# Kernel 2 stored as unnormalized exponentials and normalized in place after its reload, on GpSimd

## The chip, the cores and the metric

One Trainium2 chip, one core of it, one launch. The metric is device time of that launch in microseconds (us), lower is better. Five engines run from queues of their own and meet at semaphores: TensorE (PE), VectorE (DVE), ScalarE (ACT), GpSimd (POOL) and SyncE (SP), which issues nearly all of the transfers here.

## The reference, cut to what matters

A two-layer tower on 16 sequences of 256 tokens, width 256. The first layer's attention is a Nystrom attention with 16 heads of width 16 and 128 landmarks:

```python
Q_lm, K_lm = pairs of neighbouring tokens averaged
kernel_1 = softmax(Q @ K_lm.T)        # 256 x 128 per head
kernel_2 = softmax(Q_lm @ K_lm.T)     # 128 x 128 per head
kernel_3 = softmax(Q_lm @ K.T)        # 128 x 256 per head
X = (kernel_1 @ _iterative_inv(kernel_2)) @ (kernel_3 @ V)
# _iterative_inv: V0 = K.T / max(sum(K, axis=-2)); six rounds, each of four products
```

`max(sum(K))` is taken over all sequences and heads, so every kernel 2 must exist before the first inverse is scaled. That splits the work into two stages.

## The kernel before, in words

The program is hand-scheduled: each engine has its own list of instructions per stage, and semaphores tie them. The order in a list is the order in which an engine works; nothing is reordered.

1. A start (tokens, transforms, weights).
2. The **landmark stage** (lines 458 to 710), `for b in STEPS`, from -4 to 16, a software pipeline over the 16 sequences. In step b: PE projects sequence b+3 (`project_features` L372 for q and k, `project_tokens` L380 for v), forms the column sums of b-1 (L690), the logits of kernel 2 of b+1 (L672, read from `lmstk`) and transposes the normalized rows of b+4 (L364). ACT takes the exponentials of kernel 2 of b in two halves (L573, `expo`, double-buffered by the sequence's parity, with the row sums in `rsum`), copies q and k of b+3 (L395, L396) and the second part of b+2 (L588), and last copies yT of b+4 (L595), which lets PE project it in the next step. DVE takes the maxima of b (L608), the rest of b+2 (L622), then statistics, v of b+3 (L630), `cmax` (L635), the scaling y of b+4 (L357), the third part of b+2 (L642, which signals `parts_done`), and the reciprocal of the row sums of b (L648). POOL forms the landmark parts of b+2 (L535 to L545), the rstd of b+4 and then kernel 2 of b-1: four instructions of 128x512 elements, `k2 = expo * rinv` (L560), into a single buffer `k2`.
3. SP issues in step b, in this order: the loads of `lmstk` for b+1 (L428), the stores of the landmark parts of b+2 (L411), the stores of the token parts of b+2 (L416, they wait for `parts_done`), and the store of kernel 2 of b-1 (L511, 1 MB, it waits for the four of POOL). The last steps add repeats (L424) and the first loads of the next stage.
4. The **Nystrom stage** (lines 712 to 1122), 16 batches in a row. Kernel 2 of a sequence is loaded into `k2n` (L779) about 35 us before PE needs it. A batch has two halves of 8 heads and six rounds k in each. A round, over four units a: PE squares (L1058), ACT copies `e` (L857), POOL adds `ya` (L817, 128x32), DVE makes `gu` (L928, L931), PE takes the second product (L1081), ACT copies `ey` (L870), DVE corrects `ey` (L945), and PE squares again. In the second half, rounds 0 to 3 also hold the transposed logits of the next sequence (L995, L997) and their exponentials (L831, L834).
5. The second layer (from line 1124), which the change does not touch.

The heart of the old order, on ACT and on POOL:

```python
# ACT, before the first exponential of a half
act.wait_ge(max_done, 2 * b + f + 1)
if has(b - 2):
    act.wait_ge(k2_done, (b - 1) * CHUNK)
    act.wait_ge(col_ps, b - 1)
```

Of the kernel before, what the change touches and what calls it, by code (L numbers as in the profile page):

```python
# [19 lines left out]
F32 = mybir.dt.float32  # L20
BF16 = mybir.dt.bfloat16
I32 = mybir.dt.int32
ALU = mybir.AluOpType
# [3 lines left out]
P = 128  # L27
# [38 lines left out]
def build(nc, t):  # L66

    ctx = ExitStack()
    with ctx:
# [32 lines left out]
        minv = sb("minv", [P, 2])  # L102
        stats = sb("stats", [P, NT, 6])
# [353 lines left out]
        with ExitStack() as tmp:  # L457
# [9 lines left out]
            rinv = sb("rinv", [P, 2, H], F32, tmp)  # L467
            expo = [sb(f"expo{x}", [P, H, M], F32, tmp) for x in range(2)]
            k2 = sb("k2", [P, H, M], F32, tmp)
# [7 lines left out]
                     "rinv_done", "k2_done", "k2_stored", "col_ps", "col_done", "start_done", "last_step", "dmax_done",  # L477
# [4 lines left out]
             rinv_done, k2_done, k2_stored, col_ps, col_done, start_done, last_step, dmax_done,  # L482
             all_ps, repeated, ahead_loaded) = (sem("lm_" + n) for n in names)
            STEPS = range(-4, NB + 1)
            CHUNK = 4
# [5 lines left out]
            with nc.Block() as block:  # L491
                @block.sync
                def _(sp):
                    for b in STEPS:
# [14 lines left out]
                        if has(b - 1):  # L509
                            sp.wait_ge(k2_done, b * CHUNK)  # L510
                            sp.dma_start(k2_dram[b - 1], k2[:].rearrange("p h m -> p (h m)")).then_inc(k2_stored, 16)  # L511
# [11 lines left out]
                    sp.wait_ge(k2_stored, 16 * NB)  # L523
# [4 lines left out]
                def _(pool):  # L528
# [18 lines left out]
                    for b in STEPS:  # L547
# [50 lines left out]
                def _(dve):  # L598
# [13 lines left out]
                    for b in STEPS:  # L612
# [941 lines left out]
```

## Time and profile before

| | |
|---|---|
| runs | 1972.82 us median of 3 (1960.51, 1972.82, 1974.61) |
| profiled execution | 1967.17 us, its span 1965.0 us |
| PE busy | 1701.2 us, 87% of the span |
| DVE busy | 1278.5 us, 65% |
| ACT busy | 1071.4 us, 55% |
| POOL busy | 510.2 us, 26%; of it L560 71.0 us in 64 instructions |
| transfers | 187.18 MB, mean 95 GB/s |

The span is the time from the first to the last recorded instruction, and the profiled execution's own time is 2.2 us more. In the timeline views a row is start, duration, engine, line, operation, output and inputs, count, and in brackets how long the engine was idle before it and what released it. In a view of windows a row gives the busy time of each engine in that stretch, then TensorE's granted clock as a share of full speed, the share of time that the 16 DMA engines were busy, and GB/s.

### The profile page before, as it was taken

What the parts mean: (1) busy time and instruction counts of PE and PEld (TensorE: products, weight loads), DVE (VectorE), ACT (ScalarE), POOL (GpSimd) and SP (SyncE); (2) the same over time, 40 slices, a digit from 0 to 9 for tenths busy, and PEclk for the clock granted to TensorE, in tenths of its full rate; (3) what the DMA queues carried; (4) which work ended last, traced back from release to release, by engine and by line L of the source; (5) the groups of instructions that cost most, each with busy time, mean ns of one, the idle gap of its engine ahead of it and who ended that gap; (6) DMA issues with size and microseconds to landing.
All of it is one profiled execution on the core that took longest, in us unless ns stands there. A gap on an engine that the chain in (4) does not pass through costs nothing. (4 is left out here: it accounts for less than half of the span.)

```text
span 1965.0 us, 41371 instructions
## 1 busy us (share of the span) xinstructions
PE 1701.2 (87%) x15542; PEld 1525.0 (78%) x15542; DVE 1278.5 (65%) x3762; ACT 1071.4 (55%) x2686; POOL 510.2 (26%) x1077
## 2 busy tenths in 40 slices
PE   6777772389999999999999999999956898889886
PEld 5665562289999999999999999999954777677764
DVE  2357663366677667766776677667655677777764
ACT  1057774146665666566657665666632454445443
POOL 0059985012222222222222222222211111111110
PEclk7688886599999999999999999999977899999998
DMA  4047878133203320332033213311004244333440
GB/s 143 1 145 241 263 247 267 55 88 87 67 24 88 87 72 18 88 87 60 31 88 87 53 37 88 87 42 32 2 1 127 84 126 142 121 119 118 138 142 18
DMA packets 110261, 187.18 MB, mean 95 GB/s; under 512 B 14117, under 2 KB 88485, under 8 KB 102149
## 3 DMA queue, kind: packets, MB, share of 16 engines
q1 hardware_dynamic: 107758, 181.01, 31.3%
q10 hardware_dynamic: 2304, 3.54, 0.6%
q8 instruction: 122, 2.00, 0.4%
q14 instruction: 77, 0.63, 0.1%
HBM read 112.55 MB, written 84.54 MB: 100 GB/s over the span
## 5 line engine op out<-in xcount | busy, mean ns | idle before, releaser
L817 POOL TENSOR_TENSOR ya<-ey,e 128x32 f32<-128x32 f32 x768 | 256.0, 340 | 848.3 <-ACT e L857 843.1
L1058 PE MATMUL ps<-ey 128*128 128x144 f32 x3072 | 417.0, 289 | 3.0 <-DVE ey L945 2.7
L1081 PE MATMUL ps<-gu,e 128*128 128x144 f32 (+1 forms) x3072 | 408.6, 284 | 0.4 <-DVE gu L931 0.4
L857 ACT ACTIVATE e<-ps 128x288 f32<-128x288 f32 x768 | 296.3, 419 | 203.6 <-PE ps L1058 170.2
L1058 PEld LDWEIGHTS ps<-ey 128*128 128x128 f32 x3072 | 390.1, 191 | 13.4 <-DVE ey L945 13.0
L1081 PEld LDWEIGHTS ps<-gu,e 128*128 128x128 f32 x3072 | 383.5, 191 | 10.6 <-issue 9.3
L870 ACT ACTIVATE ey<-ps 128x288 f32<-128x288 f32 x640 | 248.2, 410 | 103.1 <-PE ps L1081 73.0
L931 DVE SCALAR_TENSOR_TENSOR gu<-ey,e 128x256 f32<-128x256 f32 x640 | 278.3, 435 | 0.0
L945 DVE SCALAR_TENSOR_TENSOR ey<-ey,ya 128x32 f32<-128x32 f32 x640 | 115.4, 190 | 185.6 <-ACT ey L870 168.1
L928 DVE SCALAR_TENSOR_TENSOR gu<-e,ey 128x32 f32<-128x32 f32 x768 | 157.4, 209 | 82.5 <-ACT e L857 79.4
L1365 PE MATMUL ps<-mask,identb 128*128 128x256 bf16 x512 | 144.0, 281 | 40.5 <-DVE nmax L1270 16.3
L1270 DVE TENSOR_REDUCE nmax<-ps 128x6 f32<-128x768 f32 x128 | 122.0, 953 | 62.4 <-PE ps L1368 62.3
L1211 ACT ACTIVATE pT<-ps 128x768 f32<-128x768 f32 x128 | 104.1, 813 | 64.8 <-PE ps L1368 64.8
L350 POOL TENSOR_TENSOR rstd<-mv,half 128x2 f32<-128x2 f32 x64 | 12.4, 194 | 475.1 <-DVE mv L346 401.4
L573 ACT ACTIVATE expo<-ps,nmax 128x128 f32<-128x128 f32 x256 | 90.3, 402 | 20.0 <-DVE nmax L608 16.6
L1365 PEld LDWEIGHTS ps<-mask,identb 128*128 128x128 bf16 x512 | 50.4, 98 | 62.2 <-DVE nmax L1270 23.2
L364 PE MATMUL ps<-ident,y 128*128 128x128 f32 x256 | 46.6, 312 | 55.0 <-DVE y L357 55.0
L973 PE MATMUL ps<-kstk,qlstk 96*128 96x256 bf16 x256 | 63.4, 283 | 34.8 <-DVE zc L908 24.6
L372 PE MATMUL ps<-yT,wq 128*128 128x256 f32 x256 | 82.0, 476 | 11.7 <-ACT yT L595 11.0
L880 DVE TENSOR_REDUCE nmaxn<-ps 128x4 f32<-128x1024 f32 x64 | 77.6, 1213 | 11.2 <-PE ps L975 11.2
L831 ACT ACTIVATE p<-ps 128x1024 f32<-128x1024 f32 x64 | 65.6, 1025 | 31.3 <-PE ps L997 31.3
L364 PEld LDWEIGHTS ps<-ident,y 128*128 128x128 f32 x256 | 32.7, 160 | 60.6 <-issue 29.8
(169 smaller groups left out, 3026.4 us busy)
## 6 DMA issues: line engine op xcount, KB each, us to landing
k_scratch<-k SPq DMA_DIRECT2D x16, 1024.0 KB, 5.7
k2n<-k_scratch SPq DMA_DIRECT2D x16, 1024.0 KB, 13.9
lmstk<-lm_parts SPq DMA_DIRECT2D x32, 384.0 KB, 6.8
qstk<-tok_parts SPq DMA_DIRECT2D x16, 768.0 KB, 5.5
kstk<-tok_parts SPq DMA_DIRECT2D x16, 768.0 KB, 8.3
tok_parts<-partsb SPq DMA_DIRECT2D x32, 384.0 KB, 2.6
tok_parts<-tok_parts SPq DMA_DIRECT2D x32, 256.0 KB, 4.6
tok_parts<-partsb SPq DMA_DIRECT2D x32, 256.0 KB, 2.9
```

The source lines that it names most:

```text
L573: last = act.activation(expo[b % 2][:, i, :], bank(4 + i // J)[:, (i % J) * M:(i % J + 1) * M], ACT.Exp, bias=nmax[:, i:i + 1], accum_out= ...
L817: pool.tensor_tensor(ya[:, a], ey[:, a, :, P:EW], e2[:, a, :, P:EW], ALU.add).then_inc(ya_done, 1)
L857: act.activation(e2[:, a], prod(a)[:, :, 0:EW], ACT.Copy).then_inc(sq_act, 1)
L870: act.activation(ey[:, a], prod(a)[:, :, 0:EW], ACT.Copy, scale=0.25).then_inc(cu_act, 1)
L928: last = dve.scalar_tensor_tensor(gu[:, a, :, P:EW], e2[:, a, :, P:EW], 0.25, ey[:, a, :, P:EW], ALU.mult, ALU.add)
L931: last = dve.scalar_tensor_tensor(gu[:, a, :, 0:P], ey[:, a, :, 0:P], 3.0, e2[:, a, :, 0:P], ALU.mult, ALU.add)
L945: dve.scalar_tensor_tensor(ey[:, a, :, P:EW], ey[:, a, :, P:EW], 4.0, ya[:, a], ALU.mult, ALU.add).then_inc(cu_dve, 1)
L1058: last = pe.matmul(prod(a)[:, i, 0:EW], ey[:, a, i, 0:P], ey[:, a, i, :], start=True, stop=True)
L1081: last = pe.matmul(prod(a)[:, i, cols], e2[:, a, i, 0:P], gu[:, a, i, cols], start=True, stop=True)
L1211: act.activation(pT[:, u % DEEP], st_banks[:, :, 0:W3], ACT.Exp, scale=0.25).then_inc(exp_done, 1)
L1270: dve.tensor_reduce(nmax[:, :, 2 * u:2 * u + 2].rearrange("p c j -> p j c"), s_banks[:, :, 0:W3].rearrange("p j (c n) -> p j c n", c=3), a ...
L1365: pe.matmul(out[:, 0:2 * P], identb[:], mask[:, int(transposed), :], start=True, stop=False)
```

## The change

Kernel 2 is no longer normalized in the landmark stage. SP stores `expo` itself, as soon as both halves of the exponentials are taken and its turn in SP's list comes. The buffer `k2` and its semaphore go; the store has one semaphore for each parity, and ACT, before it overwrites `expo` with sequence b, waits until the store of sequence b-2 has landed, where it waited for POOL's four multiplications. The reciprocals of all 16 sequences are kept in `rinv`. In the Nystrom stage POOL multiplies the reloaded `k2n` in place: four instructions of 128x512 for sequence 0 at the start, and for every later sequence one after each of rounds 0 to 3 of the second half of the batch before. PE waits for these (`k2_done`) where it waited for the load.

```diff
                         if has(b - 1):
-                            sp.wait_ge(k2_done, b * CHUNK)
-                            sp.dma_start(k2_dram[b - 1], k2[:].rearrange("p h m -> p (h m)")).then_inc(k2_stored, 16)
+                            sp.wait_ge(exp_done, 2 * b)
+                            sp.dma_start(k2_dram[b - 1], expo[(b - 1) % 2][:].rearrange("p h m -> p (h m)"))\
+                              .then_inc(k2_stored[(b - 1) % 2], 16)
...
-                        if has(b - 1):
-
-                            c = b - 1
-                            pool.wait_ge(rinv_done, c + 1)
-                            if has(c - 1):
-                                pool.wait_ge(k2_stored, c * 16)
-                            for n in range(CHUNK):
-                                some = slice(n * H // CHUNK, (n + 1) * H // CHUNK)
-                                pool.tensor_tensor(k2[:, some], expo[c % 2][:, some],
-                                                   rinv[:, c % 2, some].unsqueeze(2).to_broadcast([P, H // CHUNK, M]),
-                                                   ALU.mult).then_inc(k2_done, 1)
...
                             if has(b - 2):
-                                act.wait_ge(k2_done, (b - 1) * CHUNK)
+                                act.wait_ge(k2_stored[b % 2], b // 2 * 16)
                                 act.wait_ge(col_ps, b - 1)
...
-                            if has(b - 2):
-                                dve.wait_ge(k2_done, (b - 1) * CHUNK)
-                            dve.reciprocal(rinv[:, b % 2], rsum[:]).then_inc(rinv_done, 1)
+                            dve.reciprocal(rinv[:, b], rsum[:]).then_inc(rinv_done, 1)
...
+                    def normalize(b, x, g):
+
+                        pool.wait_ge(k2_loaded, (b + 1) * 16)
+                        some = slice(g * J, (g + 1) * J)
+                        pool.tensor_tensor(k2[x][:, some, 0:M], k2[x][:, some, 0:M],
+                                           rinv[:, b, some].unsqueeze(2).to_broadcast([P, J, M]), ALU.mult).then_inc(k2_done, 1)
...
+                                if more and half_ == 1 and k < G:
+                                    normalize(b + 1, 1 - x, k)
...
-                                pe.wait_ge(k2_loaded, b * 16 + 16)
+                                pe.wait_ge(k2_done, b * G + G)
```

What moves on the engines that wait or are waited for. First POOL in a step of the landmark stage. Before:

```order
L560 TENSOR_TENSOR k<-expo,rinv 128x512 [waits lm_rinv_done]
L560 TENSOR_TENSOR k<-expo,rinv 128x512 x3
L535 TENSOR_TENSOR lm<-q32a 128x512 [waits lm_k_done,lm_q_done]
L540 CAST lmparts<-lm 128x2x256 [waits lm_lm_step,lm_lm_stored]
L542 TENSOR_TENSOR lmrest<-lm,lmparts 128x512 [waits lm_lm_step]
L543 TENSOR_TENSOR lmparts<-lm,lmparts 128x2x256
L545 TENSOR_TENSOR lmparts<-lmrest,lmparts 128x2x256 [waits lm_lm_step]
L350 TENSOR_TENSOR rstd<-mv,half 128x2 [waits lm_ln_stat]
```

And now, in the same place (line numbers of the changed kernel):

```order
L536 TENSOR_TENSOR lm<-q32a 128x512 [waits lm_k_done,lm_q_done]
L541 CAST lmparts<-lm 128x2x256 [waits lm_lm_step,lm_lm_stored]
L543 TENSOR_TENSOR lmrest<-lm,lmparts 128x512 [waits lm_lm_step]
L544 TENSOR_TENSOR lmparts<-lm,lmparts 128x2x256
L546 TENSOR_TENSOR lmparts<-lmrest,lmparts 128x2x256 [waits lm_lm_step]
L351 TENSOR_TENSOR rstd<-mv,half 128x2 [waits lm_ln_stat]
L353 TENSOR_TENSOR rstd<-rstd,half 128x2 [waits lm_pow_step]
```

The four multiplications are gone from POOL's step and nothing takes their place.

Second, ACT in the landmark stage, from the second part of one sequence to the copies of q of the next step, with what each waits for. Before:

```order
L588 ACTIVATE partsa<-resta 128x2x512 [waits lm_rest_done]
L573 ACTIVATE expo,rsum<-ps,nmax 128x128 [waits lm_col_ps,lm_k2_done,lm_max_done]
L573 ACTIVATE expo,rsum<-ps,nmax 128x128 x7
L395 ACTIVATE q32a<-ps,bk 128x256 [waits lm_k_ps]
L396 ACTIVATE partsa<-ps,bk 128x256
L395 ACTIVATE q32a<-ps,bk 128x256
L396 ACTIVATE partsa<-ps,bk 128x256
L595 ACTIVATE yT<-ps 128x512 [waits lm_yT_ps]
```

And now:

```order
L578 ACTIVATE partsa<-resta 128x2x512 [waits lm_rest_done]
L563 ACTIVATE expo,rsum<-ps,nmax 128x128 [waits lm_col_ps,lm_k2_stored1,lm_max_done]
L563 ACTIVATE expo,rsum<-ps,nmax 128x128 x7
L396 ACTIVATE q32a<-ps,bk 128x256 [waits lm_k_ps]
L397 ACTIVATE partsa<-ps,bk 128x256
L396 ACTIVATE q32a<-ps,bk 128x256
L397 ACTIVATE partsa<-ps,bk 128x256
L585 ACTIVATE yT<-ps 128x512 [waits lm_yT_ps]
```

The order is the same; the exponentials wait for a store instead of for POOL.

Third, POOL from the end of the landmark stage into the Nystrom stage. Before, it has only the additions `ya` there:

```order
L491 UNCONDITIONAL_BRANCH
L809 UNCONDITIONAL_BRANCH
L817 TENSOR_TENSOR ya<-ey,e 128x32 x768
L762 UNCONDITIONAL_BRANCH
L1184 UNCONDITIONAL_BRANCH
```

And now, where batch 0 runs:

```order
L803 TENSOR_TENSOR k2n<-k2n,rinv 128x4x128 [waits ny_k2_loaded] x4
L816 TENSOR_TENSOR ya<-ey,e 128x32 [waits ny_sq_act] x28
L803 TENSOR_TENSOR k2n<-k2n,rinv 128x4x128 [waits ny_k2_loaded]
L816 TENSOR_TENSOR ya<-ey,e 128x32 [waits ny_sq_act] x4
L803 TENSOR_TENSOR k2n<-k2n,rinv 128x4x128 [waits ny_k2_loaded]
L816 TENSOR_TENSOR ya<-ey,e 128x32 [waits ny_sq_act] x4
```

One 128x512 multiplication now stands behind the fourth `ya` of each of four rounds in a batch.

## Rows read from the trace of the kernel before

**Rows 1.** Windows: ten steps of the landmark stage, and the Nystrom stage.
```profile
core 0: us, PE busy (x) PEld busy (x) DVE busy (x) ACT busy (x) POOL busy (x), PEclk, DMA share, GB/s
161.50:295.50 134.00, 99.99 (x760) 78.25 (x760) 94.45 (x145) 101.42 (x421) 116.97 (x108) 0.83 0.82 254
...
401.00:1444.00 1043.00, 1032.75 (x9728) 986.64 (x9728) 726.87 (x2656) 674.49 (x1573) 256.03 (x768) 0.99 0.23 62
```

**Rows 2.** Timeline of DVE: the third parts of sequences 3 and 13.
```profile
152.54 1.22 DVE L642 TENSOR_TENSOR partsa<-resta,partsa 128x1024 bf16<-128x1024 f32 x1
...
286.84 1.21 DVE L642 TENSOR_TENSOR partsa<-resta,partsa 128x1024 bf16<-128x1024 f32 x1
```

**Rows 3.** Timeline, one step: what ends before the exponentials of sequence 9.
```profile
239.42 4.04 POOL L560 TENSOR_TENSOR k<-expo,rinv 128x512 f32<-128x512 f32 x4
...
244.78 1.22 DVE L642 TENSOR_TENSOR partsa<-resta,partsa 128x1024 bf16<-128x1024 f32 x1
...
246.03 1.51 SPq L416 DMA_DIRECT2D tok_parts<-partsa  x3
...
247.28 0.37 ACT L573 ACTIVATE expo<-ps,nmax 128x128 f32<-128x128 f32 x1 [1.06 <-DVE nmax L608]
...
247.59 0.53 SPq L511 DMA_DIRECT2D k_scratch<-k  x1
```

**Rows 4.** Timeline: POOL released by a landed store, and SP's issue of sequence 14.
```profile
254.08 1.04 POOL L560 TENSOR_TENSOR k<-expo,rinv 128x512 f32<-128x512 f32 x1 [0.94 <-DMA k_scratch<-k]
...
330.31 0.35 SPq L511 DMA_DIRECT2D k_scratch<-k  x1
...
335.30 1.04 POOL L560 TENSOR_TENSOR k<-expo,rinv 128x512 f32<-128x512 f32 x1 [5.01 <-DMA k_scratch<-k]
```

**Rows 5.** Timeline of ACT, one step from first exponential to last k copy.
```profile
155.04 0.37 ACT L573 ACTIVATE expo<-ps,nmax 128x128 f32<-128x128 f32 x1 [1.06 <-DVE nmax L608]
...
163.97 0.62 ACT L396 ACTIVATE partsa<-ps,bk 128x256 bf16<-128x256 f32 x1
```

**Rows 6.** Timeline: two copies of yT, and the v additions that follow each.
```profile
233.39 0.60 ACT L595 ACTIVATE yT<-ps 128x512 f32<-128x512 f32 x1 [3.06 <-PE ps L364]
...
242.87 0.76 DVE L630 TENSOR_TENSOR vall<-ps,bv 128x256 f32<-128x256 f32 x2 [6.51 <-PE ps L380]
...
245.62 0.60 ACT L595 ACTIVATE yT<-ps 128x512 f32<-128x512 f32 x1 [1.00 <-PE ps L364]
...
252.96 0.76 DVE L630 TENSOR_TENSOR vall<-ps,bv 128x256 f32<-128x256 f32 x2 [1.80 <-PE ps L380]
```

**Rows 7.** Timeline: the scaling y alone, and met by POOL's multiplications.
```profile
244.14 0.73 DVE L357 TENSOR_SCALAR y<-h,mv,rstd 128x256 f32<-128x256 f32 x2
...
254.23 1.04 DVE L357 TENSOR_SCALAR y<-h,mv,rstd 128x256 f32<-128x256 f32 x1
...
255.08 1.09 POOL L560 TENSOR_TENSOR k<-expo,rinv 128x512 f32<-128x512 f32 x1
```

**Rows 8.** Timeline: the end of the landmark stage.
```profile
339.35 0.34 SPq L511 DMA_DIRECT2D k_scratch<-k  x1
...
351.05 3.47 DVE L904 MEMSET kstk<- 32x4096 bf16 x1 [17.47 <-PEq L491]
```

**Rows 9.** Timeline, second half of batch 5: rounds 0 and 1 around the correction.
```profile
769.58 0.47 DVE L931 SCALAR_TENSOR_TENSOR gu<-ey,e 128x256 f32<-128x256 f32 x1
...
771.32 0.81 DVE L945 SCALAR_TENSOR_TENSOR ey<-ey,ya 128x32 f32<-128x32 f32 x3 [1.27 <-ACT ey L870]
...
774.51 2.13 PE L1081 MATMUL ps<-gu,e 128*128 128x144 f32 x16
...
775.24 0.41 DVE L931 SCALAR_TENSOR_TENSOR gu<-ey,e 128x256 f32<-128x256 f32 x1
...
776.14 0.19 DVE L945 SCALAR_TENSOR_TENSOR ey<-ey,ya 128x32 f32<-128x32 f32 x1 [0.49 <-ACT ey L870]
...
776.47 1.77 PE L1058 MATMUL ps<-ey 128*128 128x144 f32 x13
```

More of the change, by code:

```diff
@@ L102, in build @@
         minv = sb("minv", [P, 2])
+        rinv = sb("rinv", [P, NB, H])
         stats = sb("stats", [P, NT, 6])
@@ L466, in build @@
             rsum = sb("rsum", [P, H], F32, tmp)
-            rinv = sb("rinv", [P, 2, H], F32, tmp)
             expo = [sb(f"expo{x}", [P, H, M], F32, tmp) for x in range(2)]
-            k2 = sb("k2", [P, H, M], F32, tmp)
             cmax = sb("cmax", [P, NB], F32, tmp)
@@ L476, in build @@
                      "lmparts_done", "parts_stored", "lm_stored", "lm_loaded", "s_ps", "max_done", "exp_done",
-                     "rinv_done", "k2_done", "k2_stored", "col_ps", "col_done", "start_done", "last_step", "dmax_done",
+                     "rinv_done", "k2_stored0", "k2_stored1", "col_ps", "col_done", "start_done", "last_step", "dmax_done",
                      "all_ps", "repeated", "ahead_loaded")
@@ L481, in build @@
              lmparts_done, parts_stored, lm_stored, lm_loaded, s_ps, max_done, exp_done,
-             rinv_done, k2_done, k2_stored, col_ps, col_done, start_done, last_step, dmax_done,
+             rinv_done, k2_stored0, k2_stored1, col_ps, col_done, start_done, last_step, dmax_done,
              all_ps, repeated, ahead_loaded) = (sem("lm_" + n) for n in names)
+            k2_stored = (k2_stored0, k2_stored1)
             STEPS = range(-4, NB + 1)
-            CHUNK = 4
             def has(c):
@@ L522, in _ @@
                                 load_stack(sp, tok_parts[0][0, a], stack, ahead_loaded)
-                    sp.wait_ge(k2_stored, 16 * NB)
+                    for stored_ in k2_stored:
+                        sp.wait_ge(stored_, 16 * NB // 2)
                     sp.wait_ge(parts_stored, ONCES * NB)
@@ L690, in _ @@
                                 last = pe.matmul(bank(0)[32 * (i % J):32 * (i % J + 1), (i // J) * M:(i // J + 1) * M],
-                                                 rinv[:, (b - 1) % 2, i:i + 1].to_broadcast([P, 32]),
+                                                 rinv[:, b - 1, i:i + 1].to_broadcast([P, 32]),
                                                  expo[(b - 1) % 2][:, i, :], start=True, stop=True)
@@ L731, in build @@
                      "cu_dve", "thin_done", "x_ps", "xT_done", "xo_ps", "out_step",
-                     "h_done", "clear", "ya_done", "repeated")
+                     "h_done", "clear", "ya_done", "repeated", "k2_done")
             (stk_loaded, k2_loaded, s_ps, nmax_done, npart_step, nparts_done, nrow_ps, nrow_done, nrow_stored,
@@ L735, in build @@
              sq_act, sq_dve, cu_ps, cu_act, cu_dve, thin_done, x_ps, xT_done, xo_ps,
-             out_step, h_done, clear, ya_done, repeated) = (sem("ny_" + n) for n in names)
+             out_step, h_done, clear, ya_done, repeated, k2_done) = (sem("ny_" + n) for n in names)
             LAST = ITERS - 1
@@ L810, in _, with first @@
                 def _(pool):
+                    def normalize(b, x, g):
[3 more added lines that the diff above has]
+                                           rinv[:, b, some].unsqueeze(2).to_broadcast([P, J, M]), ALU.mult).then_inc(k2_done, 1)
+                    def first():
+                        for g in range(G):
+                            normalize(0, 0, g)
                     def both(b, x, past, more):
@@ L818, in both @@
                                                        ALU.add).then_inc(ya_done, 1)
-                    batches(pool, lambda: None, both, lambda b, x: None)
+                                if more and half_ == 1 and k < G:
+                                    normalize(b + 1, 1 - x, k)
+                    batches(pool, first, both, lambda b, x: None)
                 @block.scalar
```

## The prediction

> **What bounds the kernel now.** I read the windows first, to see which engine fills which stage, and then the timeline of single steps. The windows show two stages with different limits [rows 1]. In the Nystrom stage PE is busy 1032.75 of 1043 us: any time that PE is made to wait there is added to the end. In the landmark stage nothing is full in that way. In ten steps of 134.0 us POOL is busy 116.97 (87%), the DMA engines 82%, ACT 101.42 us (76%), PE 99.99. POOL looks like the bound, and its four multiplications take 4.04 us of a step [rows 3]. But POOL's product is waited for by two others only, SP's store and ACT's buffer, so the question is what those two wait for, not how full POOL is. The step is 13.43 us: the third parts of sequences 3 and 13 start at 152.54 and 286.84, ten steps apart [rows 2].
>
> What sets it is a ring over two steps, read from the timeline. The end of L642 lets SP store the token parts; ACT's exponentials begin 1.3 us after that end (246.00 to 247.28 [rows 3]), held by the maxima and not by L642. From there to the yT copy, from yT through PE's q, k, v to DVE's v additions, and from them to the L642 of two steps later.
>
> **The change, part by part.**
>
> *The new wait on ACT.* Take the exponentials of sequence 9, which start at 247.28. They reuse the buffer of sequence 7. Before, that buffer was free when POOL ended at 239.42 + 4.04 = 243.46, 3.8 us early, so the old wait cost nothing [rows 3]. Now it is free when the store of sequence 7 has landed. The new store no longer waits for POOL, but in SP's list it stands behind the three token stores, which wait for L642 (ended 246.00), and those take SP to 247.54; the store itself is issued at 247.59, after the moment at which ACT wants to overwrite the buffer. Its landing: the next multiplication of POOL, which waited for this very landing, starts at 254.08, 6.5 us after the issue; at the end of the stage, with less traffic, it is 330.31 to 335.30, 5.0 us [rows 3, 4]. I take 6.1, nearer to the first since most steps are as full as that one. So from the end of L642 to the start of the exponentials it is 1.6 + 6.1 = 7.7 us, where it was 1.3. Queued behind this wait on ACT are the copies of q, the second part, the second half of the exponentials, the copies of k and yT. PE's projections wait for yT, and DVE's and POOL's work for those.
>
> *What of it stays.* ACT had slack in each step, so not all 6.4 us are added. I go around the new ring. From the first exponential to the end of the k copies, with hardly a wait in it: 155.04 to 163.97 + 0.62, 9.55 us [rows 5]; yT then starts at about 9.7. From yT's start to the v additions: 9.48 us in one step (233.39 to 242.87), 7.34 in the other (245.62 to 252.96), mean 8.4 [rows 6]. From the v additions to L642's end without POOL in the way: 242.87 to 246.00, 3.1 us [rows 3, 6]. The ring is 7.7 + 9.7 + 8.4 + 3.1 = 28.9 us over two steps, 14.45 for one. Against 13.43 that is **+1.0 us a step, +10 in ten steps**. Bounds: with the shorter landing and the quicker PE it is (6.6 + 9.7 + 7.34 + 3.1) / 2 = 13.4, nothing; with 6.5 and the slower PE (8.1 + 9.7 + 9.48 + 3.1) / 2 = 15.2, +18.
>
> *What leaving POOL gives.* POOL's 4.04 us are on no ring once ACT no longer waits for them: below nothing in that ring. They also met DVE: y takes 0.73 us alone and each of its two instructions 1.04 when the multiplications run [rows 7]; the 3.1 above counts that gain already. At the end of the stage the last multiplications (from 335.30, about 4 us) stood ahead of the last store at 339.35, with the next stage starting at 351.05 [rows 4, 8]. The store now follows the exponentials, but it also stands behind the repeats and the first loads, which need the DMA engines anyway; I give this 2 us, between 0 and the 4 of the multiplications. **Landmark stage: +8**, from -4 to +18.
>
> *The reload's multiplications.* Four of 1.04 us for sequence 0 lie in the fill of the Nystrom stage, where PE waits for other things; cost nothing. The other 60 lie on POOL behind the fourth `ya` of rounds 0 to 3, with the next `ya` over 3 us away, so POOL is not late. The cost is at DVE. When DVE and POOL both read SBUF, they take turns: L357 starts at 254.23 and ends at 255.27 instead of 0.4 us later, and POOL's next multiplication, begun at 255.08, ends at 256.17, 0.90 after DVE's end [rows 7]. In round 1, DVE's last L931 ends at 775.65, the multiplication then ends about 776.55, and the correction L945, which ran from 776.14 to 776.33, ends about 776.60. PE began the next squares at 776.47, 0.14 after the correction's end [rows 9]; it would begin at 776.74, 0.27 late. In round 0 the gap is wider, 770.05 to 771.32 = 1.27 us, and the 0.90 fit [rows 9]. After a late start the next round's gap is wider by those 0.27, so round 2 escapes, and round 3 pays again: 0.54 a batch, in 15 batches **+8**. Bounds: 0 if the turns fit after all, 12 if rounds 1, 2 and 3 all pay.
>
> The Trainium skill, SBUF — State Buffer, in "Who interferes with whom", says that a DVE instruction with two SBUF inputs contends with a GpSimd instruction that reads SBUF, and that whoever issues first holds the pair for its whole instruction while the other is fully blocked. By that rule, the trace agrees with the turn-taking above; if POOL won the turn ahead of L931, it speaks for the last rival below.
>
> **The sum.** 1967.17 (the profiled execution) + 8 + 8 = 1983. The profiled execution lies 5.65 us under the median of the runs shown, 1972.82; on that basis it is 1972.82 + 16 = 1988.8, and I say **1988 us**, 0.8% slower.
>
> **The rivals.** *The ring does not close* (0.20): the store lands in 5 us, ACT's wait is hidden, the stage stays at 13.4 a step and ends 4 us earlier, and the reload costs little: 1972.8 - 4 + 0 to 3 = 1969 to 1972. For it: ACT is idle a quarter of the stage. Against: the landing of 6.5 us stands in a full step. *POOL was the bound* (0.07): the step falls to what DMA allows, 0.82 of 13.4 = 11.0 us, or halfway, 12.2, so -12 to -24, with the end -4 and the reload +8: 1953 to 1965. It decides only if the store is issued some 6 us earlier than SP's order gives; POOL's 87% speaks for it, the place of the store against. *The slow ring* (0.13): 15.2 us a step, +16 with the end, and +8: 1997. For it: PE waits more, so its granted clock, 0.83 now, may be lower, and the step of 9.48 us becomes the usual one. *POOL goes first in the Nystrom stage* (0.10): the multiplication gets its turn before L931, whose end moves from 775.65 to about 776.7, while PE wants it for its last unit at about 774.51 + 1.5 = 776.0; 0.7 us in three rounds of 15 batches is 32 us; with the +8 of the first stage it is 2013. In the trace DVE began L931 at 775.24 while `ya` still ran, which speaks against it.
>
> **How the numbers follow.** The forecast has 0.50, the rivals 0.20, 0.07, 0.13 and 0.10. About 1% (20 us) is what a measurement of this kernel can tell from no change, since the runs shown span 14 us. Slower by more than that is above 1992.5: the last two rivals, 0.23, and a quarter of the forecast's own spread (1978 to 1998), 0.13: 0.36. Faster by over 1% is under 1953, the lower end of one rival: 0.03. The rest, 0.61, is within 1%. The range of 8 in 10 leaves out the 2013 and the values under 1966: **1966 to 2006**.
>
> **What would show it.** Right: ACT's exponentials in the landmark stage wait for the DMA of `k_scratch`, 3 to 5 us in a step; L642 repeats every 14.4 us; the Nystrom stage starts at about 359 instead of 351; in rounds 1 and 3 of the second half PE waits for L945 about 0.27 us, and the stage is 8 us longer. Wrong: no such wait on ACT, or a step of 13 us or less (the first term falls); POOL's multiplications that end before 0.9 us behind L931, or L931 itself lasting over 1 us (the second).

## The result and the profile after

The changed kernel takes 1996.05 us, median of 4 runs (1992.15 to 1998.21), against 1972.07 for the kernel before in the same comparison. The ratio is 1.0137, with a 95% interval of 1.0111 to 1.0163: slower by 1.1 to 1.6%, some 24 to 27 us. The forecast was +16 us.

| us | before | after |
|---|---|---|
| span of the profiled execution | 1965.0 | 1990.2 |
| end of the first third part (sequence 0) | 119.1 | 112.0 |
| from there to the first memset of the Nystrom stage | 232.0 | 251.3 |
| ten steps of the landmark stage | 134.3 | 153.0 |
| first 15 batches of the Nystrom stage | 988.9 | 1004.2 |
| from the last batch's last result to the end | 520.4 | 518.0 |

The 7.1 us in the second line of the table lie in the start, which the change does not touch; it varies between executions of all the kernels here (108.9 to 119.2 us). So the profile shows +12.3 us until the Nystrom stage begins (351.05 [rows 8] to 363.29), of which the landmark stage, from the end of the first third part on, is +19.3, and +15.3 in the Nystrom stage.

The page after, its head and its busy times:

```profile
span 1990.2 us, 41343 instructions
...
PE 1720.3 (86%) x15542; PEld 1534.5 (77%) x15542; DVE 1271.5 (64%) x3762; ACT 1073.8 (54%) x2686; POOL 513.7 (26%) x1077
```

The windows after, against [rows 1]: ten steps, and the Nystrom stage, which now begins at 413.5.

```profile
core 0: us, PE busy (x) PEld busy (x) DVE busy (x) ACT busy (x) POOL busy (x), PEclk, DMA share, GB/s
161.50:295.50 134.00, 95.57 (x635) 74.55 (x636) 73.24 (x130) 88.63 (x370) 60.73 (x63) 0.72 0.72 224
413.50:1472.20 1058.70, 1047.19 (x9731) 994.85 (x9731) 734.45 (x2656) 676.84 (x1573) 332.25 (x828) 0.99 0.23 61
```

In the landmark stage every engine is emptier than before, POOL most (116.97 to 60.73 us), yet less is done in the same stretch (635 matmuls, 760 before), and TensorE's granted clock fell from 0.83 to 0.72. That is the picture of a chain of waits. The third parts of sequences 3 and 13, as in [rows 2]:

```profile
147.93 1.21 DVE L632 TENSOR_TENSOR partsa<-resta,partsa 128x1024 bf16<-128x1024 f32 x1
...
300.96 1.22 DVE L632 TENSOR_TENSOR partsa<-resta,partsa 128x1024 bf16<-128x1024 f32 x1
```

That is 15.3 us a step. The timeline of two steps shows the chain (L632, L563, L620, L585 were L642, L573, L630, L595):

```profile
239.87 1.22 DVE L632 TENSOR_TENSOR partsa<-resta,partsa 128x1024 bf16<-128x1024 f32 x1
...
241.11 1.51 SPq L417 DMA_DIRECT2D tok_parts<-partsa  x3
...
242.67 0.49 SPq L510 DMA_DIRECT2D k_scratch<-expo  x1
...
248.48 0.37 ACT L563 ACTIVATE expo<-ps,nmax 128x128 f32<-128x128 f32 x1 [5.93 <-DMA k_scratch<-expo]
...
252.66 1.13 ACT L578 ACTIVATE partsa<-resta 128x1024 bf16<-128x1024 f32 x1
...
253.82 1.23 DVE L632 TENSOR_TENSOR partsa<-resta,partsa 128x1024 bf16<-128x1024 f32 x1 [0.22 <-ACT partsa L578]
...
258.57 0.60 ACT L585 ACTIVATE yT<-ps 128x512 f32<-128x512 f32 x1 [0.52 <-PE ps L365]
...
259.22 3.78 PE L373 MATMUL ps<-yT,wq 128*128 128x256 f32 x8 [0.69 <-ACT yT L585]
262.79 2.69 PE L373 MATMUL ps<-yT,wk 128*128 128x256 f32 x8
...
268.45 0.75 DVE L620 TENSOR_TENSOR vall<-ps,bv 128x256 f32<-128x256 f32 x2 [6.26 <-PE ps L381]
...
270.36 1.22 DVE L632 TENSOR_TENSOR partsa<-resta,partsa 128x1024 bf16<-128x1024 f32 x1
```

L632 ends at 241.09, SP issues the store behind the token parts, and ACT waits for its landing until 248.48. From there two paths lead to a later L632. The short one goes through ACT's second part (L578) to the L632 of the next step: 241.09 to 255.05, 13.96 us. The long one goes through yT, PE and the v additions to 271.58: 30.5 us for two steps. The waits from 115 to 350 us:

```profile
PE ps L660 <- ACT expo L563: 58.3, 20, 6.1
ACT expo L563 <- DMA k_scratch<-expo: 47.8, 10, 7.1
...
ACT expo L563 <- issue: 16.9, 3, 6.6
```

Columns are the total, the times and the longest; "issue" is idle time for which the profile shows no releaser. Before the change ACT's exponentials waited for no store, but 16.6 us in 9 waits for the maxima, and PE waited for them once, for 1.8 us. PE's 58.3 us follow from ACT's: the logits need the banks that the late exponentials still read. Last, the end of the stage, against [rows 8]:

```profile
351.42 0.43 SPq L510 DMA_DIRECT2D k_scratch<-expo  x1
```
```profile
363.29 3.47 DVE L905 MEMSET kstk<- 32x4096 bf16 x1 [9.26 <-PEq L490]
```

In the Nystrom stage the windows of single batches, a clean one, one with the clock at 0.97, and one with a long hold at DVE:

```profile
480.83:546.66 65.83, 65.36 (x623) 61.95 (x623) 46.30 (x168) 42.73 (x99) 21.41 (x52) 1.00 0.26 67
...
679.99:748.38 68.39, 67.28 (x623) 63.65 (x623) 47.90 (x168) 42.68 (x99) 20.82 (x52) 0.98 0.23 63
...
1284.35:1351.84 67.49, 67.03 (x623) 63.62 (x623) 46.62 (x167) 42.73 (x99) 21.41 (x52) 0.97 0.23 64
```

A clean batch of the kernel before took 65.31 us, one at 0.97 took 66.98:

```profile
533.31:598.62 65.31, 64.86 (x623) 61.87 (x623) 45.98 (x168) 42.57 (x99) 16.35 (x48) 1.00 0.25 66
...
729.25:796.23 66.98, 66.54 (x624) 63.55 (x623) 46.34 (x168) 42.56 (x99) 16.30 (x48) 0.97 0.23 64
```

Round 1 of the second half of a clean batch after:

```profile
1061.66 1.32 POOL L803 TENSOR_TENSOR k2n<-k2n,rinv 128x512 f32<-128x512 f32 x1
1061.66 0.41 DVE L932 SCALAR_TENSOR_TENSOR gu<-ey,e 128x256 f32<-128x256 f32 x1
1062.57 0.81 DVE L946 SCALAR_TENSOR_TENSOR ey<-ey,ya 128x32 f32<-128x32 f32 x3 [0.49 <-ACT ey L871]
1063.08 2.01 PEld L1059 LDWEIGHTS ps<-ey 128*128 128x128 f32 x16 [0.22 <-DVE ey L946]
1063.08 2.23 PE L1059 MATMUL ps<-ey 128*128 128x144 f32 x16
```

POOL's multiplication waits out L932, so it ends at 1062.98 instead of 1062.70, and the first correction L946, wanted at 1062.57, is held behind it. The squares wait for it and begin 5.00 us after those of the round before; before the change it was 4.82.

### The profile page after: what moved, and what is told of

It is laid out like the page before. It is cut to its first block and busy times, and to the rows that moved or that the text cites. A ratio compares the mean times of both kernels' runs of the same rounds, so it can differ in the third digit from the quotient of the medians.

```text
span 1990.2 us, 41343 instructions
## 1 busy us (share of the span) xinstructions
PE 1720.3 (86%) x15542; PEld 1534.5 (77%) x15542; DVE 1271.5 (64%) x3762; ACT 1073.8 (54%) x2686; POOL 513.7 (26%) x1077
## 5 line engine op out<-in xcount | busy, mean ns | idle before, releaser
L1059 PEld LDWEIGHTS ps<-ey 128*128 128x128 f32 x3072 | 391.2, 191 | 19.3 <-DVE ey L946 18.6
L932 DVE SCALAR_TENSOR_TENSOR gu<-ey,e 128x256 f32<-128x256 f32 x640 | 279.4, 436 | 0.0
L946 DVE SCALAR_TENSOR_TENSOR ey<-ey,ya 128x32 f32<-128x32 f32 x640 | 120.1, 200 | 187.7 <-ACT ey L871 174.8
L929 DVE SCALAR_TENSOR_TENSOR gu<-e,ey 128x32 f32<-128x32 f32 x768 | 157.0, 209 | 83.5 <-ACT e L858 80.3
L563 ACT ACTIVATE expo<-ps,nmax 128x128 f32<-128x128 f32 x256 | 91.2, 423 | 66.1 <-DMA k_scratch<-expo 47.8
L373 PE MATMUL ps<-yT,wq 128*128 128x256 f32 x256 | 90.7, 516 | 12.1 <-ACT yT L585 11.4
L803 POOL TENSOR_TENSOR k2n<-k2n,rinv 128x512 f32<-128x512 f32 x64 | 81.2, 1271 | 43.3 <-DMA k2n<-k_scratch 43.3
L373 PEld LDWEIGHTS ps<-yT,wq 128*128 128x128 f32 x256 | 62.9, 258 | 29.2 <-ACT yT L585 17.1
L881 DVE TENSOR_REDUCE nmaxn<-ps 128x4 f32<-128x1024 f32 x64 | 77.5, 1210 | 11.1 <-PE ps L976 11.1
## 6 DMA issues: line engine op xcount, KB each, us to landing
k2n<-k_scratch SPq DMA_DIRECT2D x16, 1024.0 KB, 13.9
```

The costliest lines, as they stand in the source:

```text
L373: last = pe.matmul(bank(out)[:, a * L:(a + 1) * L], w[:, k, a * P:(a + 1) * P], yT[:, k, :], start=k == 0, stop=k == NK - 1)
L929: last = dve.scalar_tensor_tensor(gu[:, a, :, P:EW], e2[:, a, :, P:EW], 0.25, ey[:, a, :, P:EW], ALU.mult, ALU.add)
L932: last = dve.scalar_tensor_tensor(gu[:, a, :, 0:P], ey[:, a, :, 0:P], 3.0, e2[:, a, :, 0:P], ALU.mult, ALU.add)
L946: dve.scalar_tensor_tensor(ey[:, a, :, P:EW], ey[:, a, :, P:EW], 4.0, ya[:, a], ALU.mult, ALU.add).then_inc(cu_dve, 1)
L1059: last = pe.matmul(prod(a)[:, i, 0:EW], ey[:, a, i, 0:P], ey[:, a, i, :], start=True, stop=True)
```

## The experiments

All were timed beside the kernel before on the same chip, whose median was 1968.7, 1970.1 and 1968.3 us in the three groups. "Step" is a tenth of the time from the end of the third part of sequence 3 to the end of that of sequence 13; "Nystrom" is the time from the first product of batch 0 to the last result of batch 15. Both come from one profiled execution of each kernel; the same landmark code gave a step of 13.4 in "before" and 13.75 in "before + multiplications", so a difference of 0.3 us in a step says nothing.

| kernel | median us | ratio, 95% | step | Nystrom |
|---|---|---|---|---|
| before | 1972.07 | | 13.4 | 1043.4 |
| after | 1996.05 | 1.0137 (1.0111, 1.0163) | 15.3 | 1058.7 |
| store early | 1952.39 | 0.9897 (0.9849, 0.9945) | 13.0 | 1053.5 |
| three buffers | 1968.53 | 0.9999 (0.9977, 1.002) | 13.3 | 1061.1 |
| three buffers, dead work on POOL | 1970.93 | 1.0011 (0.9988, 1.0035) | 13.45 | 1053.8 |
| PE kept busy | 1993.49 | 1.0138 (1.0104, 1.0173) | 15.3 | 1057.4 |
| before + multiplications in Nystrom | 1983.68 | 1.0075 (1.0051, 1.0099) | 13.75 | 1056.7 |
| behind rounds 1 to 4 of the first half | 2013.18 | 1.022 (1.0193, 1.0247) | 15.3 | 1072.2 |
| all four in the gap between halves | 1983.38 | 1.0062 (1.0039, 1.0085) | 15.3 | 1042.5 |
| early store and gap | 1942.05 | 0.9868 (0.9828, 0.9908) | 11.3 | 1044.7 |
| the same again | 1938.28 | 0.9856 (0.9822, 0.9889) | 11.3 | 1044.1 |
| the same with three buffers | 1947.98 | 0.9885 (0.9834, 0.9935) | 12.3 | 1043.8 |

### The wait on the landing

**Store early.** SP issues the store of kernel 2 ahead of the two groups that wait for POOL's and DVE's parts; nothing else differs from the changed kernel.

```diff
+                        if has(b - 1):
+                            sp.wait_ge(exp_done, 2 * b)
+                            sp.dma_start(k2_dram[b - 1], expo[(b - 1) % 2]...)
                         if has(b + 2):
                             c = b + 2
                             sp.wait_ge(lmparts_done, ...)
...
-                        if has(b - 1):
-                            sp.wait_ge(exp_done, 2 * b)
-                            sp.dma_start(k2_dram[b - 1], expo[(b - 1) % 2]...)
```

> The changed kernel with one edit: SP issues the store of kernel 2 right behind the loads of lmstk, ahead of the landmark and token stores, instead of last in its step. The ring (L642 ends, token stores, store, landing, ACT's exponentials, yT, PE, L642) is cut at its first link, nothing else changes. Theory of the ring: the wait of ACT on k_scratch (47.8 us in the changed kernel) falls under 5 us, the step falls from 15.3 to 13.4 us or less, the landmark stage loses about 20 us, the Nystrom stage keeps its +15: about 1996 - 20 = 1976 us. Rival 'the DMA engines or PE's clock slow the stage, the wait is a symptom': step stays at 15 us, 1996 us.

1952.39 us: faster than the kernel before, and 44 us under the changed one, where 20 had been expected. The profiled execution is the slowest of its four (1965.16; the others 1941.67 to 1958.26), so its profile shows less of the gain than the median does. Its waits from 115 to 330 us:

```profile
ACT expo L563 <- DVE nmax L598: 17.5, 11, 4.9
```

and its timeline, one step:

```profile
237.83 1.21 DVE L632 TENSOR_TENSOR partsa<-resta,partsa 128x1024 bf16<-128x1024 f32 x1
...
241.77 0.46 SPq L502 DMA_DIRECT2D k_scratch<-expo  x1
...
254.06 0.37 ACT L563 ACTIVATE expo<-ps,nmax 128x128 f32<-128x128 f32 x1 [1.91 <-DVE nmax L598]
```

ACT waits for the maxima again, as before the change, and for no store. The landing itself got longer, 7.3 us from issue by the page against 5.8 in the changed kernel, but it starts early enough: the store that these exponentials need is issued at 241.77, 12.3 us ahead of them.

**Three buffers.** The issue stays late, but ACT waits for the store of three sequences back.

```diff
-            expo = [sb(f"expo{x}", [P, H, M], F32, tmp) for x in range(2)]
+            expo = [sb(f"expo{x}", [P, H, M], F32, tmp) for x in range(3)]
...
-                            if has(b - 2):
-                                act.wait_ge(k2_stored[b % 2], b // 2 * 16)
-                                act.wait_ge(col_ps, b - 1)
+                            if has(b - 3):
+                                act.wait_ge(k2_stored[b % 3], b // 3 * 16)
+                                act.wait_ge(col_ps, b - 2)
```

The edit also lets ACT wait for older column sums of PE (`col_ps`), which "store early" leaves alone.

> The changed kernel with a third buffer for expo, so that ACT waits for the store of sequence b-3; SP's order and all transfers stay. Ring theory: ACT has a whole step more, the wait is gone, step 12.5 to 13.4 us, about 1996 - 20 to -30 = 1966 to 1976 us. If POOL was the bound before, the step falls to 12.2 or less and the stage ends 12 us or more earlier than before's. Rival 'not the wait': 1996 us.

1968.53 us, a step of 13.3. Undone in another way, the wait gives back 27.5 us. With the run above, which keeps the wait on the column sums and the two buffers, this shows that the long step comes from the wait on the landing: with POOL's multiplications gone in both, the step is as short as before once this wait is gone.

**Three buffers, dead work on POOL.** The same, with the four multiplications of 128x512 back in POOL's step, into a buffer that nobody stores; ACT waits for them two sequences back. Their result is used nowhere.

```diff
+                        if has(b - 1):
+                            c = b - 1
+                            pool.wait_ge(rinv_done, c + 1)
+                            ...
+                            for n in range(4):
+                                pool.tensor_tensor(k2d[:, some], expo[c % 3][:, some], ...).then_inc(k2d_done, 1)
```

> The kernel with three buffers for expo, with POOL's four multiplications of 128x512 added back at their old place in the landmark stage, into a buffer that nothing reads (dead work; the output is the reference's). Asks what leaving POOL gave by itself. If nothing in the ring: landmark steps stay at 13.3 us, the stage within 3 us of 221, 1968 us. If POOL was a bound or slows DVE: steps of 13.4 to 14 us, 1972 to 1978 us.

1970.93 us, no difference that can be measured from the run without them (the intervals overlap), and the step rises by 0.15 us, less than two profiles of the same code differ, where 4 us of work came back. At a step of 13.4 us POOL was not the bound.

**PE kept busy.** TensorE's clock is low in the long steps, so either PE's legs are long because of the clock, or the clock is only a sign. The first half of the logits is computed four times instead of once, in PE's idle time.

```diff
-                            for i in range(f * HALF, (f + 1) * HALF):
+                            for i in list(range(f * HALF, (f + 1) * HALF)) * (4 if f == 0 and has(c - 1) else 1):
```

> The changed kernel in which PE repeats the first half of the logits three times more (24 extra matmuls a step, same values into the same banks), in the time when it waits for ACT's exponentials: its clock should not fall there. In the changed kernel the way from yT to the v additions takes 9.6 us of a ring of 30.6 us over two steps, in steps at full clock 7.3 to 7.5. Theory 'the ring was longer than forecast through PE's clock': 9.6 falls to about 8, the step from 15.3 to 14.5, 8 us less: 1988 us. Rival 'the clock doesn't matter, the extra work delays': 1996 us or more.

1993.49 us, between the two values expected and not to be told from the changed kernel, and the step stays at 15.3. The granted clock rose only from 0.72 to 0.79 in the ten steps, and the mean from yT to the v additions fell from 9.5 to 8.7 us, but from there to the end of L632 it rose from 3.6 to 4.8. A row of its timeline says why:

```profile
250.82 1.22 DVE L632 TENSOR_TENSOR partsa<-resta,partsa 128x1024 bf16<-128x1024 f32 x1 [3.43 <-ACT partsa L578]
```

In every second step L632 was now held by ACT's second part, the short path above, which no faster PE can shorten. In the other steps PE still waited, up to 3.56 us for the load of `lmstk`, and q still took 3.78 us. So this run does not settle how much a full clock would give.

### The multiplications in the Nystrom stage

**Before, with multiplications by ones.** The kernel before, and in its Nystrom stage the changed kernel's 60 multiplications of `k2n`, by ones, with PE waiting for them.

```diff
+                                if more and half_ == 1 and k < G:
+                                    pool.wait_ge(k2_loaded, (b + 2) * 16)
+                                    some = slice(k * J, (k + 1) * J)
+                                    pool.tensor_tensor(k2[1 - x][:, some, 0:M], k2[1 - x][:, some, 0:M],
+                                                       uno[:, some]..., ALU.mult).then_inc(dead_done, 1)
```

> The kernel before, with the landmark stage as it was, and four added multiplications of the reloaded kernel 2 by ones, at the same places of the Nystrom stage as in the changed kernel. The Nystrom half of the change alone. Theory: batches of 65.3 us become 65.8 (+8 us), plus 0 to 8 us for more dips of TensorE's clock: 1980 to 1988 us against 1972. If the two halves of the change add up, what is missing to 1996 is the landmark stage's 12 us or so (its +19 less the 7 us that the start was quicker in that profile). Rival 'POOL goes first': +32 us, 2004.

1983.68 us, +15 on its own comparison (interval +10 to +20), and 1056.7 us for the stage, 13.3 more than before. The forecast had 8 for this part; this expectation, which already allowed for more dips of the clock, held.

**Behind rounds 1 to 4 of the first half.** There the gaps looked wider.

```diff
-                                if more and half_ == 1 and k < G:
-                                    normalize(b + 1, 1 - x, k)
+                                if more and half_ == 0 and 1 <= k <= G:
+                                    normalize(b + 1, 1 - x, k - 1)
```

> The changed kernel with POOL's four multiplications of a batch behind rounds 1 to 4 of the first half instead of 0 to 3 of the second. In the first half DVE has a reduction from PSUM between L931 and L945, and in the trace of before L945 follows the last ya by 1.4 us instead of 0.9. Theory of turn-taking between DVE and POOL: every batch loses its 0.5 us, 8 us in all, and if the added dips of the clock come with the longer batch another 7: 1981 to 1988 us. Rival 'it is the added wait k2_done or POOL's load in general': 1996 us.

2013.18 us: a bad miss, 17 us worse than the changed kernel. Its timeline, in a round whose squares are 6.06 us apart where they were 5.22:

```profile
1039.55 1.32 POOL L803 TENSOR_TENSOR k2n<-k2n,rinv 128x512 f32<-128x512 f32 x1
1039.56 0.41 DVE L932 SCALAR_TENSOR_TENSOR gu<-ey,e 128x256 f32<-128x256 f32 x1
1039.89 1.02 DVE L929 SCALAR_TENSOR_TENSOR gu<-e,ey 128x32 f32<-128x32 f32 x1
1040.13 1.39 ACT L871 ACTIVATE ey<-ps 128x288 f32<-128x288 f32 x3 [1.08 <-PE ps L1082]
1040.83 0.41 DVE L932 SCALAR_TENSOR_TENSOR gu<-ey,e 128x256 f32<-128x256 f32 x1
1041.30 0.54 PEld L1082 LDWEIGHTS ps<-gu,e 128*128 128x128 f32 x4 [0.51 <-DVE gu L932]
```

The multiplication falls behind the third L932, not the fourth. It then takes the turn ahead of the fourth unit's L929, which lasts 1.02 us instead of 0.24, and L932 for that unit, and with it PE, are late. This is the rival "POOL goes first", in two rounds of a batch. Instructions of L929 that last 1.02 us stand in this profile 30 times, two in each of 15 batches, and never in the changed kernel's. What decides is not how wide the gap is, but whether DVE has an instruction of PE's path ready when POOL's turn comes.

**All four in the gap between the halves.** Behind the last round of the first half DVE next has only short instructions that take one of their inputs from PSUM.

```diff
-                                if more and half_ == 1 and k < G:
-                                    normalize(b + 1, 1 - x, k)
+                                if more and half_ == 0 and k == LAST:
+                                    for g in range(G):
+                                        normalize(b + 1, 1 - x, g)
```

> The changed kernel with POOL's four multiplications of a batch together behind the last round of the first half. There DVE has no instruction with two inputs from SBUF for about 6 us (L949, L920 and L922 read PSUM and one tensor), and POOL's next ya is 6.2 us away against 4 x 1.04. Turn-taking theory: batches without a dip of the clock are 65.3 us again instead of 65.8, the multiplications take 1.04 us each: 8 us less than 1996, and as much again if the dips go back to four: 1980 to 1988 us. Rival 'POOL's load as such, or PE's wait for k2_done, costs': batches stay at 65.8 and the time at 1996 us.

1983.38 us, 12.7 less than the changed kernel; the Nystrom stage is back at 1042.5, and the landmark stage is as long as in the changed kernel. The four on POOL's timeline, and a batch in the windows:

```profile
1047.43 4.03 POOL L803 TENSOR_TENSOR k2n<-k2n,rinv 128x512 f32<-128x512 f32 x4
```
```profile
488.85:554.17 65.32, 64.88 (x624) 61.88 (x623) 46.03 (x168) 42.57 (x99) 20.04 (x52) 1.00 0.25 68
```

The same 64 multiplications cost nothing here. Their median is 1.034 us; in the changed kernel it is 1.320.

### Both mended, and the clock

**Early store and gap.** Both edits together.

> Both repairs: the store of kernel 2 right behind the loads of lmstk, and the multiplications behind the last round of the first half. Landmark stage as in the run with the early store (221 us from the first L642 to the next stage, 11 less than before), batches of 65.3 us as before: about 1952 - 8 to -12 = 1940 to 1946 us against 1969 to 1972 for the kernel before. If the two parts do not add up, 1952 us.

1942.05 us, 1.3% faster than the kernel before and 2.7% faster than the changed one. The surprise is the step: 11.3 us, with the landmark stage's code of "store early", whose step was 13.0. So the program was run a second time, and once with a third buffer.

> The same program as the one with the early store and the multiplications in the gap, a second time. Its landmark stage took 11.3 us a step, where the program with the early store alone, whose landmark stage is the same, took 13.0. If the step depends on how the stage happens to lock in, this profile may show a step between 11.3 and 13.0 and the times spread over 1934 to 1965 us. If the 11.3 came from the program, it repeats: 11.3 us a step and a median near 1942 us.

> Early store and gap, and a third buffer for the exponentials, so that the wait on the landing cannot bind at all. If the early store already takes this wait off the ring, nothing is gained: 1942 us, within the spread of the program without the third buffer. If a part of it still binds in some steps, the step falls to 11.2 us in all executions: 1930 to 1937 us.

The same program repeats 11.3 and 1938.28 us. The third buffer gives nothing: 1947.98 us, with an interval that overlaps both. But its one profiled execution holds both kinds of step. Windows of the run with three buffers:

```profile
151.70:207.10 55.40, 42.82 (x372) 33.27 (x372) 41.13 (x76) 48.26 (x201) 35.04 (x35) 0.97 0.95 300
207.10:249.70 42.60, 34.10 (x236) 26.42 (x236) 27.07 (x46) 32.92 (x138) 21.74 (x21) 0.76 0.82 257
```

Five steps of 11.1 us at a granted clock of 0.97, then three of 14.2 at 0.76, of one program. In the five short steps the DMA engines are busy 95% and POOL 35.04 us, 7.0 in a step. That is close to the 11.0 us that the rival "POOL was the bound" gave as what the DMA allows, under its condition of an earlier store. In the kernel before POOL was busy 11.7 us of each step (116.97 us in ten steps, [rows 1]). So at this pace POOL's old load would not fit, by this estimate, and taking the multiplications from POOL would be worth something once the store is early; no run tried the early store with POOL's work in place. PE at the place of the turn, with three buffers:

```profile
208.41 0.62 PE L660 MATMUL ps<-lmstk 96*128 96x128 bf16 x8 [2.34 <-ACT expo L563]
...
210.35 3.78 PE L373 MATMUL ps<-yT,wq 128*128 128x256 f32 x8 [0.88 <-ACT yT L585]
213.93 3.15 PE L373 MATMUL ps<-yT,wk 128*128 128x256 f32 x8
```

and the same place in the run with two buffers:

```profile
207.58 0.62 PE L660 MATMUL ps<-lmstk 96*128 96x128 bf16 x8 [2.50 <-ACT expo L563]
...
209.52 3.39 PE L373 MATMUL ps<-yT,wq 128*128 128x256 f32 x8 [0.88 <-ACT yT L585]
212.75 1.89 PE L373 MATMUL ps<-yT,wk 128*128 128x256 f32 x8
```

PE waits about as long in both, and works on q at the lower of its two levels, 1.2 GHz. In the second the clock is back at 2.4 GHz before k (1.89 us), in the first only during it (3.15), and the next three steps are long. The landmark stage can thus have short and long steps in one program. That q and k, 1.7 us longer together at this place, are what starts the long ones, and the clock not their companion, is argued from this order of events; no run held the clock fixed. Nor is it shown why "store early", with the same landmark code, had a step of 13.0 in its one profile; its runs reach from 1941.67 to 1965.16.

## Why the prediction was right, and where it was off

The forecast, slower by 16 us, had the right sign and both places, and 1996.05 lies in its range; the slowdown is 24 to 27 us, 1.2 to 1.4%, where 0.61 of the chance had been put within 1% and 0.36 above. Each of the two terms came out above its own upper bound, the landmark stage at 19.3 against 18 and the Nystrom stage at 15.3 against 12; the total stayed in the range because the range was widened for the rivals.

*The new wait on ACT: right.* Predicted 7.7 us from the end of L642 to the exponentials, of it 6.1 for the landing. Measured 7.5 on average over ten steps; the page gives 5.8 from issue to landing; and two runs that take the wait away, each in its own manner, are faster by 27.5 and 44 us.

*The ring: right in kind, undersized.* Predicted 7.7 + 9.7 + 8.4 + 3.1 = 28.9 us over two steps, +10 in ten. Measured, as means over the ten rings that start with the L632 of sequences 3 to 12, 7.5 + 9.9 + 9.5 + 3.6, together 30.6, a step of 15.3 and +18.7. The terms that were mis-sized are the leg from yT to the v additions, 8.4 against 9.5, and the last, 3.1 against 3.6. In the first the rows show PE's clock: q takes 3.78 us and k 2.69 in the rows above, and q takes 1.99 at the full clock (at 246.26 in the kernel before). I had averaged the two legs of the kernel before, at a clock of 0.83, though the new wait left PE idle for 58.3 us behind the exponentials, and the clock was 0.72. The rival "slow ring" named this and had 15.2 us a step; it was the better forecast for this stage. In the second the rows show a path that I did not draw: from the landing through ACT's exponentials, its copies and L578 to the next L632, 13.96 us for one step. From the third part of sequence 3 to that of 14 the steps of the changed kernel alternate between 13.9 to 14.5 us and 16.3 to 16.7. It does not rule out the lower bound of 13.4, though: with that bound's landing of 5.0 instead of the 5.7 in these rows it gives 13.2.

*The steps outside the ten: put at nothing.* The sum took +10 for ten steps as the whole stage, but from the third part of sequence 0 to that of 15 there are 15. The two behind the ten took 19.9 us before and 26.3 after, +6.5, and the exponentials wait for a store there too. The three ahead of the ten took 34.7 and 37.2, +2.5; no exponentials wait for a store yet, and these three take 32.7 to 37.8 in the runs here, whatever the kernel. So no term held 9.0 us. The landmark stage is 18.7 + 9.0, less the 8.3 that follow: 19.3 but for rounding.

*The end of the stage: undersized.* I gave 2 us, at most the 4 of the last multiplications. Between the end of the third part of sequence 15 and the memset the time fell from 43.1 to 34.8, 8.3 us. It is 34.2 to 36.4 in all the kernels that store `expo`, also with POOL's dead work, and 44.5 in the other one that stores normalized values. The multiplications of sequence 15 had waited 5.01 us for the store of 14 to leave the single buffer, in [rows 4], and then ran 4.0 us ahead of the last store. Both went, 9.1 us, about what was gained. I had the row of this wait and used it only for the duration of a landing. From the last store's issue to the memset it is 11.7 us before (351.05 - 339.35) and 11.9 after (363.29 - 351.42).

*POOL is not the bound: right at a step of 13.4 us.* The dead multiplications moved the step by 0.15 us. The prediction says that only SP's store and ACT's buffer wait for POOL's product; DVE's reciprocal waited for it too, as the change shows, and the profile of before has no such wait. With the early store the rival's step of 11 us did appear, with POOL busy 7.0 us of it.

*The reload's multiplications: the mechanism was right, 8 us of 15.* A clean batch went from 65.31 to 65.83 us, 0.52 against the predicted 0.54. The split was not quite as drawn: in batch 9, from squares to squares, rounds 1 to 4 grew by 0.18, 0.08, 0.18 and 0.09 us, where I had 0.27 for rounds 1 and 3. Of the +15.3 in 15 batches this makes 7.8. In two rounds of batch 4 POOL went first, as in the last rival:

```profile
730.77 1.04 POOL L803 TENSOR_TENSOR k2n<-k2n,rinv 128x512 f32<-128x512 f32 x1
730.79 1.31 DVE L932 SCALAR_TENSOR_TENSOR gu<-ey,e 128x256 f32<-128x256 f32 x1
732.15 0.54 PEld L1082 LDWEIGHTS ps<-gu,e 128*128 128x128 f32 x4 [0.40 <-DVE gu L932]
```

L932 lasts 1.31 us instead of 0.41, and this batch costs 0.9 us more than its like. The Trainium skill, SBUF — State Buffer, "Who interferes with whom", has the first to issue hold the pair while the other is fully blocked. The trace agrees that the second waits the first one out: L932 ends 0.29 us after POOL's instruction here, and POOL's ends 0.91 after L932 in the clean batch. Which of them issued first the recorded starts do not tell: of the 60, POOL's is 0.01 us ahead in 43 and 0.15 behind in 15, and it loses all of these, and 0.02 ahead in the two where it wins. It happened 2 times in 60 at the changed places, and in two rounds of every batch where the multiplications stood in the first half.

The rest, about 6.6 us (15.3 - 7.8 - 0.9), I had not forecast. Of the 14 batches behind the first, 8 ran at a granted clock of 0.97 or 0.98, against 4 before, and each costs about 1.67 us more than one at 1.00 (67.49 - 65.83; before, 66.98 - 65.31). Counted in the same way in the windows of all runs, the five profiles whose rounds are undisturbed (before, the gap, both with the early store, and three buffers with both) have exactly 4 such batches each, every third or fourth one. The seven with a multiplication behind single rounds have 8, 4 ("store early"), 9, 6, 9, 7 and 8, 7.3 on average. That is 3.3 more, 5.5 us. So more dips come with the disturbed rounds, in six of the seven; by what way is open, and no run held the one and changed the other.

*The sum.* The forecast's +8 and +8 became +19.3 and +15.3; in the profile a start 7.1 us shorter and an end 2.4 shorter leave 25.2 of it. Taken from medians of runs, with the landmark stage as changed and the Nystrom stage free, "gap" is 12 us over its kernel before (ratio 1.0062), and putting the multiplications back at the changed places costs 12.7, of which 7.8 are the turns and the rest is less than the 7.5 that the dips and the long holds cost in the profile. The two make about 25, within the 24 to 27 that were measured; that the first is 12 in the medians and 19.3 in the profile's landmark stage is left open, since each kernel has one profile and the starts differ by up to 10 us.

## What to carry to other kernels

When a buffer's release moves from the engine that read it to a landed store, look first where that store stands in its queue: here the same store, issued ahead of two groups that wait for other engines, turned a loss of 1.4% into a gain of 1.0%. Work that only fills another engine's idle time should go where the engine with which it takes turns has nothing on the critical path, even if all of it goes there at once; four multiplications in one such gap cost nothing, and one behind each of four rounds cost 13 to 15 us. And when a wait is added to a stage where TensorE is partly idle, price its legs at the lower clock, draw every path back to the waiting instruction, not the longest alone, and count all the steps in which the wait falls.

## What the runs showed of the hardware

- When POOL and DVE take turns, the second waits for the end of the first: a 128x512 multiplication on POOL lasts 1.32 us instead of 1.03 when DVE's 128x256 holds the turn, and a DVE instruction that comes second lasts 1.02 instead of 0.24 (128x32) or 1.31 instead of 0.41 (128x256).
- The order of two recorded starts does not tell who gets the turn when they are this near: POOL is recorded 0.01 us ahead of L932 at 1039.55 and loses, and 0.02 ahead at 730.77 and wins. In a schedule whose rounds repeat, the same side wins nearly each time: DVE in 58 of 60 at the changed places, and POOL ahead of L929 in the same two rounds of all 15 batches with the multiplications in the first half.
- TensorE's clock fell now and then in a stage where PE is busy 99% of the time, at a cost of 1.7 us each: in exactly 4 of 14 batches with undisturbed rounds, in five profiles, and in 4 to 9 with some rounds 0.1 to 0.8 us longer, in seven.
- A 1 MB store took 5.8 us from issue to landing (median) behind the token stores, and 7.3 us ahead of them, with more traffic in the same ten steps (266 GB/s against 224).
- One program ran its landmark stage at 11.1 us a step with a granted clock of 0.97 and at 14.2 with 0.76, in one execution.
